# A four-layer conditioned transformer on one core: the first layer's attention started on half of its QKV tiles, gates repeated by DMA, factor columns by tensor_scalar

**Trace summary.** One profiled execution on the slowest core, in us unless ns is written; L12 is line 12 of the kernel. 1 busy time (PEld: TensorE's weight loads), 2 busy tenths in 40 slices (PEclk: granted clock), 3 DMA queues, 4 the chain that ended last, 5 costly groups with the idle time before them and its releaser, 6 DMA issues.

```text
span 550.1 us, 8504 instructions
## 1 busy us (share of the span) xinstructions
PE 394.2 (72%) x3201; PEld 261.3 (47%) x3201; DVE 358.1 (65%) x1134; ACT 128.2 (23%) x222; POOL 165.6 (30%) x167
## 2 busy tenths in 40 slices
PE   2599987336281875565799878567688947897697
PEld 1445756234160654454345764245334734355337
DVE  4643249999999798895546795887556163466411
ACT  1021122000000101111233002685221203573230
POOL 3100773552708354501101414601300212132202
PEclk9996667676776877976699759689999968699899
DMA  8942300000010100011000030000000000000001
GB/s 202 225 95 51 67 0 2 4 8 5 7 12 0 12 7 8 11 13 12 0 0 2 0 92 1 0 1 3 1 0 2 1 0 0 1 2 3 1 0 43
DMA packets 27112, 12.33 MB, mean 22 GB/s; under 512 B 22136, under 2 KB 25760, under 8 KB 26992
## 3 DMA queue, kind: packets, MB, share of 16 engines
q1 hardware_dynamic: 26428, 10.47, 9.4%
q10 hardware_dynamic: 644, 1.33, 1.0%
HBM read 10.09 MB, written 1.70 MB: 21 GB/s over the span
## 4 chain that ended last, share of the span: by engine, by line
PE 45%; DVE 41%; issue 5%; ACT 3%; DMA 2%; POOL 2%; SPq 0%; DVEq 0%; POOLq 0%; ACTq 0%
PE ps L280 10%; PE ps L281 8%; DVE fcol L723 8%; PE ps L672 6%; DVE fcol L738 5%; PE ps L293 4%; DVE kexp L999 3%; PE ps L439 3%; PE ps L358 3%; PE ps L532 3%; PE ps L561 2%; DVE xn L863 2%; DVE rowmax L966 2%; DVE Pm L726 1%; PE ps L369 1%
## 5 line engine op out<-in xcount | busy, mean ns | idle before, releaser
L1307 POOL TENSOR_TENSOR x<-x,delta 128x144 f32<-128x144 f32 x48 | 23.5, 492 | 123.0 <-DVE delta L1023 66.6
L293 PE MATMUL ps<-W,ident 64*64 64x66 f32 x128 | 17.7, 273 | 54.0 <-DVE W L741 53.6
L293 PEld LDWEIGHTS ps<-W,ident 64*64 64x64 f32 x128 | 12.7, 170 | 66.6 <-DVE W L741 60.2
L280 PE MATMUL ps<-xmT,w 128*128 128x512 f32 (+1 forms) x60 | 35.2, 670 | 8.3 <-DVE xmT L878 8.3
L1332 POOL TENSOR_TENSOR kexp<-probs,qkv 128x2304 f32<-128x2304 f32 x4 | 24.4, 6097 | 46.6 <-ACT probs L1226 46.6
L672 PE MATMUL ps<-w,hT 128*128 128x144 f32 (+1 forms) x240 | 38.3, 323 | 0.0
L1370 POOL COPY vexp<-qkv 32x144 f32<-32x144 f32 x64 | 24.0, 375 | 45.5 <-ACT qkv L1177 41.8
L672 PEld LDWEIGHTS ps<-w,hT 128*128 128x128 f32 (+1 forms) x240 | 35.5, 218 | 1.6 <-issue 1.2
L1226 ACT ACTIVATE probs<-probs 128x512 f32<-128x512 f32 (+1 forms) x24 | 13.5, 561 | 94.7 <-DVE probs L970 84.6
L723 DVE SCALAR_TENSOR_TENSOR fcol<-W,RD,neg_below 64x1 f32<-64x1 f32 x32 | 35.3, 1103 | 0.0
L1332 POOL TENSOR_TENSOR hT<-probs,qkv 128x2304 f32<-128x2304 f32 x4 | 24.4, 6095 | 35.2 <-ACT probs L1226 29.6
(11 more groups left out here) (174 smaller groups left out, 915.5 us busy)
## 6 DMA issues: line engine op xcount, KB each, us to landing
kexp<-rot_w_dram SPq DMA_DIRECT2D x1, 2560.0 KB, 24.1
hT<-ada_w_dram SPq DMA_DIRECT2D x3, 540.0 KB, 7.8
w<-fc_w_dram SPq DMA_DIRECT2D x2, 432.0 KB, 15.4
w<-fc_w_dram SPq DMA_DIRECT2D x2, 360.0 KB, 15.2
wq<-qkv_w_dram SPq DMA_DIRECT2D x2, 324.0 KB, 14.1
x<-x_in_dram SPq DMA_DIRECT2D x2, 288.0 KB, 7.3
o_scratch<-kexp SPq DMA_DIRECT2D x32, 18.0 KB
o<-o_scratch SPq DMA_DIRECT2D x8, 72.0 KB, 1.9
```

The lines of the kernel that those rows point to most:

```text
L280: pe.matmul(dst, lhs(0, k0), rhs(0, k0), start=True, stop=False)
L293: mm = pe.matmul(ps[0:R, 7, ROW2 * i:ROW2 * i + stop - k], ident[0:R, k + i:k + i + 1].to_broadcast([R, R]), src[:, k:stop], start=True, s ...
L1307: g.tensor_tensor(x[:, t, :], x[:, t, :], delta[:, t % 4, :], ALU.add).then_inc(done, 1)
```

**Old kernel.**

| what | value |
| --- | --- |
| time of the runs | 550.11, 553.5, 555.0 us; median 553.5 |
| the profiled execution | 552.35 us, its span 550.1 us |
| granted TensorE clock, mean of the span | 0.817 of full speed |
| busy: PE, DVE, POOL, ACT | 394.2, 358.1, 165.6, 128.2 us |
| start of L0's attention (first sum on PE follows the product at 55.86) | about 62 us |
| fc1 of L0, fc2 of L0 and QKV of L1, attention of L1, fc1 of L1 | from 266.4, 300.4, 357.8, 395.8 us |

**Reference program.**

```
L0:  ada = silu(c) @ ada_w + ada_b            # six 144-wide rows per sequence: shift, scale, gate, twice
     h = layernorm(x)*(1+scale) + shift;  q,k,v = h @ qkv_w + qkv_b     # 16 heads of 9
     a = softmax(einsum('nthd,ntkd->nthk', q*9**-0.5, k))               # within one token, over its 16 heads
     o = einsum('nthk,ntkd->nthd', a, v).transpose(0,2,1,3).reshape(n,t,144)
     x = x + gate_msa * (o @ proj_w + proj_b);  x = x + gate_mlp * mlp(modulated layernorm(x))
L1:  the same block with attention over the 32 tokens of a sequence, q and k layer-normalised by head
L2:  U = qr(P).Q                              # P is 144x64
     R = expm(A)                              # A 64x64 skew for each sequence, from silu(c) @ W.T + b
     x = x + ((x@U) @ R - x@U) @ U.T
L3:  L1's block without the norm on q and k
```

**Modification.**

**(a) The plan of L0.** The attention's steps begin when four of the eight QKV tiles are there. The other four tiles are projected in step 0, the generators of the rotation are made in step 1, the modulation and the gates by sequence of L1 and L3 in steps 2 and 3, and expm stands in steps 4 to 9 (two parts a step in steps 4 to 7). Chain steps: 2 ahead of the attention, 30 in it (three a step, one of them ahead of everything else in the step), 15 in L0's fc1 and fc2 as before, 20 in L1's attention (two a step), none in L1's fc1. Several buffers change place so that this fits; the products of the heads no longer share memory with the rotation's weights.

**(b) The gates.** ACT stores the gates by sequence to DRAM, and SP reads them back 32 times repeated, four DMAs a block, into a buffer with two slots. The 24 matmuls of `L358` and the 24 copies are gone.

**(c) The factor columns.** `fcol` was a scalar_tensor_tensor whose two tensor inputs (`X` and `neg_below`) lie in SBUF; it is a tensor_scalar with two scalar pointers. The second pivot row `row2` stays in PSUM (`r2`), so what reads it reads PSUM.

**(d) The division by the sum** moves from DVE (`L1001`) to POOL (`normalise_heads`), and writes to a buffer with a slot for each tile.

**(e) expm.** The additions of multiples of the identity are folded into five masks; DVE makes four masked copies of the generators in one go (`generators`, two SBUF inputs each), and reads products out of PSUM that ACT copied before.

```diff
-CH_START, CH_QKV, CH_MOD, CH_GATES = 3, 1, 3, 1
-CH_SUM, CH_EXPM, CH_TAIL, CH_L1 = 2, 2, 0, 0
+CH_STATS, CH_APPLY = 1, 1
+CH_L0 = [(1, 1, 1), (1, 1, 1), (1, 1, 1), (1, 1, 1), (1, 1, 1), (1, 1, 1), (1, 1, 1), (1, 1, 1),
+         (1, 0, 1), (1, 0, 1), (1, 0, 1)]
+CH_L1 = 2
-EXPM_AT = [()] + [(0, 1)] + [(e,) for e in range(2, EXPM)]
+EXPM_AT = [(), (), (), (), (0, 1), (2, 3), (4, 5), (6, 7), (8,), (9,), ()]
...
+            def load_gates(n):
+                sp.wait_ge(gate_st[n], 16)
+                for b in range(B):
+                    src = g_dram[n].rearrange("(t b) f -> b t f", b=B)[b].unsqueeze(0).to_broadcast([TOK, T, 2 * D])
+                    sp.dma_start(gates[TOK * b:TOK * b + TOK, n % 2].rearrange("p t g f -> p t (g f)"),
+                                 src).then_inc(gate_ld[n], 16)
...
-                f = mark(v.scalar_tensor_tensor(out=fcol[:, k:k + 1], in0=X[:, k:k + 1], scalar=RD[:, k:k + 1],
-                                                in1=neg_below[:, k:k + 1], op0=ALU.mult, op1=ALU.mult))
+                f = mark(v.tensor_scalar(fcol[:, k:k + 1], X[:, k:k + 1], RD[:, k:k + 1], neg_below[:, k:k + 1],
+                                         ALU.mult, ALU.mult))
...
+                v.wait_ge(ld_v, 32)
+                v.wait_ge(ld_const, 16 * 3)
+                for i, buf in enumerate((A, pol, K2[:], EF[:, 0])):
+                    ins = v.tensor_tensor(buf, A2, pmask[:, i].unsqueeze(1).to_broadcast([P, PAIRS, R]), ALU.mult)
+                ins.then_inc(a_ready, 1)
...
-                    for i in range(2):
-                        hs = slice(HC * i, HC * i + HC)
-                        link(v.tensor_reduce(dst[:, hs], prod[:, hs], AX.X, ALU.add))
-                        chain(share(CH_EXPM, i, 2))
-                    v.tensor_tensor(dst, dst, rinv[:, t % 2, :].unsqueeze(2).to_broadcast([P, HEADS, DH]),
-                                    ALU.mult).then_inc(heads_out, 1)
+                    v.tensor_reduce(dst[:, 0:HC], prod[:, 0:HC], AX.X, ALU.add)
+                    chain(steps)
+                    v.tensor_reduce(dst[:, HC:HEADS], prod[:, HC:HEADS], AX.X, ALU.add).then_inc(wsum_done, 1)
...
+                    def normalise_heads(t):
+
+                        g.wait_ge(wsum_done, t + 1)
+                        g.wait_ge(rinv_done, t + 1)
+                        dst = o_heads[:, t].rearrange("p (h d) -> p h d", h=HEADS)
+                        g.tensor_tensor(dst, dst, rinv[:, t % 4, :].unsqueeze(2).to_broadcast([P, HEADS, DH]),
+                                        ALU.mult).then_inc(heads_out, 1)
```

More of the change, by code:

```diff
@@ L67, in fused_blocks @@
 def fused_blocks(nc, x_in, cond_t, ada_w, qkv_w, proj_w, fc1_w, fc2_w, qk_gb, rot_w, p_in, pt_in,
-                 eye, head_mask, below, seq_mask, skew, out):
+                 eye, head_mask, below, poly_mask, out):
     with ExitStack() as ctx:
@@ L204, in fused_blocks @@
         QKV_BANK = [[4 + t % 3 if t < QKV_FIRST[n] else 7 for t in range(T)] for n in range(NB)]
-        SPREAD_BANK = [2 + i % 3 if i < T else i % 2 for i in range(NB * T)]
+        V_BANK = 2
         O_BANK = (2, 3, 3)
@@ L607, in _ @@
                 for st in range(0 if n else ATT0):
+                    first, mid, late = CH_L0[st]
+                    chain(first)
                     if 0 <= st - 3 < T:
@@ L614, in _ @@
                     if st == 0:
-                        for i in range(T):
-                            spread_gates(i)
-                            chain(share(CH_GATES, i, T))
-                    elif st < EXPM:
+                        for t in range(HT, T):
+                            project_qkv(t)
+                            chain(share(late, t - HT, HT))
+                    elif st == 1:
+                        rotation_generators(late)
+                    elif st <= NB:
+                        modulate_attention(st - 1)
+                        modulate_mlp_and_gates(st - 1)
+                        chain(late)
+                    else:
                         for i, e in enumerate(EXPM_AT[st]):
-                            expm(e, share(CH_EXPM, i, len(EXPM_AT[st])))
-                    else:
-                        chain(CH_TAIL)
+                            expm(e, 0 if i else late)
+                        if not EXPM_AT[st]:
+                            chain(late)
                     if st == ATT0 - 2:
@@ L1011, in gate1 @@
                         v.wait_ge(x_end, T * n)
-                    if n == 1 and t == 0:
-                        v.wait_ge(gate_sb, T * NB)
-                    v.tensor_tensor(delta[:, t % 4, :], ps[:, O_BANK[n], 0:D], gates[:, n, t, 0, :],
+                    v.tensor_tensor(delta[:, t % 4, :], ps[:, O_BANK[n], 0:D], gates[:, n % 2, t, 0, :],
                                     ALU.mult).then_inc(gated1, 1)
@@ L1177, in qkv_out @@
                     a.copy(qkv[:, t, :], ps[:, QKV_BANK[n][t], 0:QKV]).then_inc(qkv_sb, 1)
-                for t in range(QKV_FIRST[n]):
+                if n == 0:
+                    second_modulation(0)
+                for t in range(QKV_FIRST[n] if n else HT):
                     qkv_out(t)
@@ L1433 @@
     scale = 2.0 ** -SQUARINGS
-    ij = np.sign(np.arange(R)[None] - np.arange(R)[:, None])
+    ij = np.sign(np.arange(R)[None] - np.arange(R)[:, None]) * scale
+    eye = np.eye(R)
+    cf = [1.0 / factorial(i) for i in range(9)]
+    masks = np.stack([ij, cf[7] * ij + cf[6] * eye, cf[4] * ij + cf[3] * eye, ij + eye, eye], 1)
     arrays = {
```

361 lines of the change are left out of this document (171 added, 190 removed).

**Predicted.** DVE was taken to bound L0's attention, stalled by POOL. Terms: L0's attention -80, its fc1 -6, L1's attention +38.5, its fc1 -7, sum -54.5 from 552.35 us: 498, or 499 us for the median; range 462 to 540.

**Effect.** Change in run time: -7.7%.

The changed kernel takes **510.3 us** (median of 4 runs, 509.35 to 511.11) against 552.5 us beside it: a ratio of 0.9235, with an interval of 0.9187 to 0.9283. Forecast were 499 us and a range of 462 to 540. The gain is 42 us instead of 54.5. In the experiments each kernel is given by its median and by its ratio to the kernel before on the same chip; one of them (e8) ran mostly in disturbed executions, and its time is not used.

What follows compares the result with a forecast made beforehand.

Steps and rivals of the forecast that it cites:

- The first step: L0's attention: DVE instructions with two SBUF tensor inputs stand still while POOL runs a tensor_tensor; 55.9 us lost.
- The second rival: L0's attention: the new fcol form still stands still while POOL runs; fc1 at 220, time 533 us; chance 7%.
- The row that the prediction went by: L751 at 233.28, a 64x1 SBUF-to-SBUF tensor_scalar: 0.13 us inside a POOL addition; fcol was taken at 0.2.
- the form of fcol alone ends the stalls: L0's attention: fcol as tensor_scalar with scalar columns takes 0.2 us and frees DVE of the 55.9 us lost.
- POOL's list: L0's attention: POOL's products, additions and divisions take 98 us up to its last division.
- the term of the waits: L0's attention: 44 us of POOL waits: 16 in steps 0 to 3, 8 in step 4, 10 in steps 5 to 7, 10 hand-offs.
- hand-offs: L0's attention: 10 us of waits over eight steps, with PE at a granted clock of 0.58 to 0.73.
- The average step: L0's attention: 142 / 8 = 17.8 us a step, agreeing with PE's 17.5 of work.
- One sign that the prediction had named against itself: L0's attention: the prediction would be wrong if POOL's divisions are preceded by long idle times for DVE.
- the third rival: L0's attention: POOL's division closes a loop, POOL and DVE alternate near 25 us a step; time 575 us; chance 6%.
- 20 chain steps would fill DVE's idle time: L1's attention: DVE becomes the bound, 25.5 + 44 + 2 for waits at the ends = 71.5 us, 38.5 us more.
- the upper bound: L1's attention: at most 50.5 us more, if each of 20 broadcasts costs DVE a bounce of 0.60 us.

Runs made afterwards that it cites:

- e8: Changed kernel with expm's parts one later, each step's last broadcast ahead of expm, and one chain step per step of L1's attention: 495.2 to 506.7 us.
- e1: Changed kernel with only the two fcol operations as scalar_tensor_tensor on two SBUF tensors again: 543.7 us (0.9873).
- e2: Kernel before with only the two fcol operations made tensor_scalar with two scalar columns: 540.4 us (0.9808).
- e6: Kernel before with fcol as tensor_scalar and the second pivot row kept in PSUM: 525.5 us (0.9494).
- e5: Changed kernel with only expm's first part in step 4 and parts 1 to 8 in pairs in steps 5 to 8: 504.1 us (0.9161).
- e10: Changed kernel with POOL's division of a tile behind the next tile's product with the values instead of ahead of it: 511.1 us (0.9242).

**Why the prediction was right, and where it missed.**

**The stalls.** The first step, that DVE stands still in instructions with two SBUF tensors while POOL runs a tensor_tensor, was right, and e1 prices it: 35 us of the 72.5. The Trainium skill ("SBUF — State Buffer", section Who interferes with whom) says that a DVE instruction with two SBUF inputs contends with a GpSimd instruction that reads SBUF. e1, e2 and e6 agree, with fcol rows of up to 6.1 us, and W<-ps,fcol,W with one SBUF tensor passes in 0.28. The second rival, by which the new form stays locked, fell for fcol: all 126 rows of it take 0.25 to 0.27 us. The stall that it named exists all the same, in `L918` on 72x8 (3.66 us). The row that the prediction went by had fcol's own shape, 64x1; what lets that shape pass no run tests. The step that failed here is that the form of fcol alone ends the stalls: e2 shows that the stall then moves to the next such line, and that the second row's move to PSUM, which I passed over as a change of place, carries more than half of it in the kernel before (3 of 5%). That the chain's stalls ended was luck in this step: the move was in the change, but not in the reasoning.

**L0's attention.** Start 23.0 for 25, POOL's list 98 for 98, tail 16.5 for 19 (177.4 to 193.9). The step that failed is the term of the waits: 44 forecast, 56 measured. Steps 0 to 3 took 19.6 for 16, step 4 11.8 for 8, steps 5 to 7 20.2 for 10 and 10 shared with hand-offs, and 4.5 after. What it left out is that expm's second part waits for ACT behind the first and holds the next tile's sums (7.65 us); in e5, where that wait is gone, fc1 comes 9 us earlier. The average step was 19.2 us for 17.8. One sign that the prediction had named against itself came: POOL's divisions are preceded by 52 us of idle time for DVE. But the loop of the third rival, closed by the division's place, isn't what paces the stage: the step is not 24.6 us, and with the division behind the product (e10) the waits are as long and stand at the products instead. Which loop through PE and DVE sets the step, no run settles.

**L1's attention.** The step that failed is that 20 chain steps would fill DVE's idle time. Busy went from 28.5 to 71.1 us, 42.5 for a forecast of 44; idle went from 9.5 to 14.1, where my sum leaves 4 (2, and 2 more in the last 5 us of the stage, which the window of the earlier trace rows leaves out). DVE's waits in the stage, total, times and longest:

```profile
DVE delta L1015 <- PE ps L294: 3.4, 1, 3.4
DVE rowmax L970 <- PE ps L558: 3.0, 2, 1.6
DVE SG L755 <- PE ps L306: 1.1, 2, 0.8
DVE qk_sum L955 <- ACT xn L1158: 0.6, 1, 0.6
DVE qk_rs L958 <- ACT qk_mean L1164: 0.5, 1, 0.5
```

They are 8.6 us, and were 8.8 before: the chain steps filled none of them, and the short gaps inside the steps came on top. So 20 steps of 2.3 us were added whole. The broadcasts, for which the upper bound allowed 12 us, cost 1.1: that bound, 50.5, holds the stage, though not for the reason it was made.

**The rest.** The gates' 6.6 and fc1 of L1's 7.0 came as forecast, and the gates' loads, 5.7 us each at the median, held up nothing that the stages show.

**What to carry to other kernels.**

Where POOL works for long on SBUF, count the SBUF tensors of every DVE instruction beside it, and change all that have two: changing the longest row only hands its wait to the next one. Then read the durations of those with one as well, as the 72x8 tensor_scalar shows. Work moved to hide is hidden only by idle time of the engine that does it, and not by all of that: a chain step cost some 0.7 us in L0's sums, 1.0 in fc1 and 2.3 in a stage that DVE already set. And the place where an engine waits is not yet the cause: before moving that instruction, ask what the one behind it would wait for.

**What the runs showed of the hardware.**

I had not expected that a 64-number tensor_scalar with two scalar columns costs more than the two-tensor form when nothing disturbs it (0.256 against 0.202 us) and still wins by 35 us. Nor that, under the same POOL product, a tensor_scalar on 64x1 passes in 0.26 us and one on 72x8 stands for 3.66. Nor that the granted clock could be lifted from 0.52 to 0.88 by matmuls without purpose and the stage not get shorter.
